# Cross attention of two quantised layers: queries and keys turned by TensorE and kept in fp32, four heads in four row groups, one mask addition and one maximum for each unit

**Trace summary.** How to read it: one execution, slowest core, us unless ns; L and a number is a source line. 1 busy time by engine, 2 the same in 40 slices (tenths; PEclk the granted TensorE clock), 3 DMA queues, 4 the chain that set the end, 5 groups by cost and what they waited for, 6 DMA issues and landing times.

```text
span 960.2 us, 14343 instructions; the slowest of 8 cores (950.4 to 960.2 us)
## 1 busy us (share of the span) xinstructions
PE 711.9 (74%) x5288; PEld 390.1 (41%) x5288; DVE 692.1 (72%) x1381; ACT 546.3 (57%) x813; POOL 306.5 (32%) x301
## 2 busy tenths in 40 slices
PE   0376699999979975767876266646788678688877
PEld 0245333333323343645653124435233455355645
DVE  6868688888989558688875869756797665655452
ACT  4746268888758852746774236647366445244543
POOL 4846000000720307335752645446007323100000
PEclk9987589999979966678787557858598667666969
DMA  8100400000000040030010000220000510300000
GB/s 231 44 1 1 111 1 2 2 1 1 1 1 2 1 106 1 1 84 1 1 44 14 10 28 0 87 75 1 1 2 1 107 43 1 97 17 26 1 1 13
DMA packets 13927, 27.84 MB, mean 29 GB/s; under 512 B 834, under 2 KB 10018, under 8 KB 13602
## 3 DMA queue, kind: packets, MB, share of 16 engines
q1 hardware_dynamic: 13858, 26.93, 10.8%
HBM read 26.61 MB, written 0.32 MB: 28 GB/s over the span
## 4 chain that ended last, share of the span: by engine, by line
PE 42%; DVE 28%; ACT 7%; issue 5%; POOL 4%; DVEq 4%; POOLq 3%; ACTq 0%
PE ps L1212 7%; PE ps L1184 7%; DVE mx L1834 6%; PE ps L1160 5%; PE ps L1111 3%; PE ps L1119 3%; PE ps L1295 3%; DVE arena L1936 2%; DVE mx L1939 2%; PE ps L1173 2%; DVE q L1730 1%; PE ps L1309 1%; POOL xs L674 1%; PE ps L1528 1%; DVE arena L2098 1%
## 5 line engine op out<-in xcount | busy, mean ns | idle before, releaser
L1834 DVE TENSOR_REDUCE mx<-ps 128x1 f32<-128x1024 f32 x160 | 193.7, 1218 | 32.0 <-PE ps L1160 32.0
L908 ACT ACTIVATE work<-ps 128x512 f32<-128x512 f32 x320 | 186.0, 594 | 51.7 <-PE ps L1184 46.6
L1184 PE MATMUL ps<-arena 112*128 112x512 bf16 (+1 forms) x384 | 124.6, 360 | 3.2 <-ACT arena L926 2.2
L1212 PE MATMUL ps<-work,values 128*32 128x256 f32 (+2 forms) x1344 | 109.9, 399 | 0.8 <-ACT oT L934 0.5
L1160 PE MATMUL ps<-arena 112*128 112x512 bf16 x320 | 104.0, 413 | 7.6 <-DVE mx L1834 4.6
L1119 PE MATMUL ps<-ident,stk 128*112 128x128 bf16 x640 | 61.4, 274 | 40.1 <-DVE stk L1765 25.8
L1111 PE MATMUL ps<-weights,work 96*128 96x288 bf16 (+5 forms) x276 | 77.2, 446 | 17.3 <-DVE arena L2098 10.5
L1119 PEld LDWEIGHTS ps<-ident,stk 128*112 128x112 bf16 x640 | 56.5, 178 | 49.6 <-DVE stk L1765 32.4
L1184 PEld LDWEIGHTS ps<-arena 112*128 112x128 bf16 x384 | 35.3, 99 | 82.0 <-issue 38.2
L784 POOL TENSOR_TENSOR arena<-arena,mx 128x1232 f32<-128x1232 f32 x20 | 45.1, 2256 | 57.7 <-DVE mx L1939 57.3
L926 ACT ACTIVATE arena<-ps 2x512 bf16<-2x512 bf16 (+2 forms) x44 | 30.6, 695 | 56.6 <-PE ps L1173 56.6
(11 more groups left out here) (219 smaller groups left out, 1463.9 us busy)
## 6 DMA issues: line engine op xcount, KB each, us to landing
arena<-in_wrows_dram SPq DMA_DIRECT2D x5, 648.0 KB, 7.7
stk<-in_wrows_dram SPq DMA_DIRECT2D x5, 648.0 KB, 9.8
bias_row<-in_bias_dram SPq DMA_DIRECT2D x2, 1584.0 KB, 12.8
arena<-in_wctxT_dram SPq DMA_DIRECT2D x2, 1296.0 KB, 10.9
sw_row<-weight_scales_dram SPq DMA_DIRECT2D x2, 864.0 KB, 5.3
weights<-in_wfc_dram SPq DMA_DIRECT2D x4, 432.0 KB, 9.8
sw_row<-weight_scales_dram SPq DMA_DIRECT2D x2, 720.0 KB, 4.3
arena<-in_wkvT_dram SPq DMA_DIRECT2D x2, 648.0 KB, 6.0
```

Of the source, the lines that this page charges most:

```text
L908: act.activation(probs[0:kn, slot, half * 512:(half + 1) * 512], ps[0:kn, half, :], ACT.Exp).then_inc(at.exp_done, 1)
L1184: ins = pe.matmul(ps[0:kn, half, (q % 2) * SQ:(q % 2) * SQ + w], kk[0:SK, h, k0:k0 + kn], qstk[0:SK, h, q0:q0 + w], start=True, stop=True)
L1212: ins = pe.matmul(ps[32 * q:32 * q + VW, 6, o0:o0 + SQ], value_columns(vals, kn, kt, units[i].block(q)[0]), probs[0:kn, slot, q * SQ:(q + ...
L1834: dve.tensor_reduce(mx[:, j, i, 0:1], src, AX.X, ALU.max).then_inc(at.pass1_free, 1)
```

**Starting point.**

| | before |
|---|---|
| time, median of 3 runs | 960.89 us (959.7 to 961.21) |
| profiled execution, its own time | 962.0 us |
| its span, slowest core | 960.2 us (cores 950.4 to 960.2) |
| PE busy | 711.9 us (74%) |
| DVE busy | 692.1 us (72%) |
| ACT busy | 546.3 us (57%) |
| GpSimd busy | 306.5 us (32%) |
| granted TensorE clock, cores | 0.797 to 0.814 of full speed |

**Task.**

```python
# layers 0 and 1 (B=2, 1024 tokens, C=288, H=16 heads of D=18, context S2=154); quant_act: int8 rows, scale s
h = layer_norm(x, ln2_g, ln2_b, 1e-05)
q8, s, sm = quant_act(h)
q = quant_linear(q8, s, sm, wq2, bq2).reshape(b, n, H, D)   # acc * (s * sw) + b, sw: scale of each output column
k = (cond @ wk2.T + bk2).reshape(b, t, H, D)
v = (cond @ wv2.T + bv2).reshape(b, t, H, D)
a = attn(q, k, v, mask[:, None, :, :])                      # softmax(q k / sqrt(D) + mask) v
a8, sa, sma = quant_act(a)
x = x + quant_linear(a8, sa, sma, wo2, bo2)
```

**Patch.** The queries are no longer computed by tile but turned at once: for each group of four heads and each 512 tokens, PE multiplies the weights (as the stationary operand, 32 columns for each head) with the turned int8 activations, so that head r of the group lands on partitions 32r to 32r+17. DVE multiplies by the scale of the tokens (spread over all partitions by small matmuls), ACT multiplies by the scale of the weights and adds the bias, both now a value for each partition. The scales of the weights in that order are loaded by four small transfers. The keys are computed turned as well, with one addition of the bias. Both stay in fp32, and the stacks of the cross attention are gone. A unit is now four heads of 256 queries in both layers; its eight score matmuls are fp32 with 18 rows, in four row groups, into four PSUM banks. DVE adds the mask to all 1232 columns in one instruction. The turned probabilities use two banks in four pieces, which ACT copies at step s for unit s-2.

```diff
+class FourHeads:
+    def __init__(self, g, pair):
+        self.g, self.pair = g, pair
+    def outputs(self, attn):
+        cols = attn[:, QT * self.pair:QT * (self.pair + 1), NB * self.g * D:NB * (self.g + 1) * D]
+        return dims(cols, "p a (q d) -> p q a d", q=NB)
...
+        turned_bias = sb("turned_bias", [P, 2, 2 * NB])
+        turned_sw = sb("turned_sw", [P, 2, NB])
...
+        kT = dims(kreg[:, 0:NB * S2], "p (g s) -> p g s", g=NB)
         o = H * S2 // 2
         MK = S2 // 2
         masked = dims(kreg[:, o:o + 4 * NT * S2], "p (j t s) -> p j t s", j=4, t=NT)
-        o += 4 * NT * S2
+        o += 3 * NT * S2
+        token_scale = kreg[:, o:o + S]
...
+        qT = [dims(qreg[:, o:o + NB * S], "p (g n) -> p g n", g=NB),
+              dims(stk_mem[:, 2 * H * SK:2 * H * SK + NB * SQ], "p (g n) -> p g n", g=NB)]
...
+                if part == 0:
+                    turned = scratch[0, O_Q2:O_O2].rearrange("(g r d) -> r d g", g=NB, r=NB)
+                    for r in range(NB):
+                        sp.dma_start(turned_sw[32 * r:32 * r + D, l, :], turned[r], allow_slow_non_contiguous=True).then_inc(turned_sw_loaded, 16)
...
-                if l == 0:
-                    pool.wait_ge(wt_ready, WP)
-                    restore_stacks()
-                for t in range(nt):
-                    pool.wait_ge(st_q2.acc_free, g0 + t + 3)
-                    pool.tensor_tensor(prod[:, t % 2, 0:C], prod[:, t % 2, 0:C], bias_row[:, O_Q2:O_Q2 + C], ALU.add)\
-                        .then_inc(st_q2.x_ready, 1)
...
-                scale_rows(l * 5 + 2, hbuf, ("cross", l))
-                for kt in range(2):
-                    keys_mid("cross", l, kt)
-                for step in range(nt + 2):
...
+                scale_rows(l * 5 + 2, hbuf)
+                for k in range(q_groups[l * 5 + 2]):
+                    w = min(4, nt) * P
+                    act.wait_ge(at_cross.scale_mm, 2 * l + k + 1)
+                    act.activation(token_scale[:, k * 512:k * 512 + w], ps[:, 3, 0:w], ACT.Copy).then_inc(at_cross.scale_ready, 1)
+                act.wait_ge(turned_sw_loaded, (l + 1) * NB * 16)
+                act.wait_ge(bias_scaled, l + 1)
+                for b, (g, half) in enumerate(q_blocks[l]):
+                    w = min(4, nt) * P
+                    block_of = qT[l][:, g, half * 512:half * 512 + w]
+                    act.wait_ge(at_cross.q_scaled, q_block_base[l] + b + 1)
+                    act.activation(block_of, block_of, ACT.Identity, bias=turned_bias[:, l, g:g + 1],
+                                   scale=turned_sw[:, l, g:g + 1]).then_inc(at_cross.q_ready, 1)
                 def step(s, unit, count, on):
                     at = at_cross
-                    if on(3):
-                        j = (s - 3) % 2
-                        act.wait_ge(at.pv_done, count(3) + 1)
-                        for kt in range(2):
-                            act.wait_ge(at.et_ready, 2 * count(3) + kt + 1)
-                            act.activation(probs[0:MK, 2 * j + kt, :], dims(ps[0:MK, 2 * kt:2 * kt + 2, :], "p a n -> p (a n)"),
-                                           ACT.Copy).then_inc(at.probs_ready, 1)
                     if on(4):
                         act.wait_ge(at.pv_done, count(4) + 3)
                         act.wait_ge(at.otr_ready, count(4) + 1)
                         act.activation(oT[:, 0:256], ps[:, 6, 0:256], ACT.Copy).then_inc(at.ot_ready, 1)
+                    if on(2):
+                        j = (s - 2) % 2
+                        act.wait_ge(at.pv_done, count(2) + 1)
+                        for b in range(4):
+                            act.wait_ge(at.et_ready, 4 * count(2) + b + 1)
+                            act.activation(probs[0:MK, 2 * j + b // 2, (b % 2) * 512:(b % 2 + 1) * 512], ps[0:MK, 4 + b % 2, :],
+                                           ACT.Copy).then_inc(at.probs_ready, 1)
                     if on(1):
                         slot = (s - 1) % 4
                         act.wait_ge(at.less_ready, count(1) + 1)
...
+            def cross_keys_and_values():
+                for g in range(NB):
+                    for c in range(CT):
+                        for r in range(NB):
+                            o0 = (NB * g + r) * D
+                            pe.matmul(ps[32 * r:32 * r + VW, 4 + g // 2, 256 * (g % 2):256 * (g % 2) + S2], wkv[:, c, o0:o0 + VW],
+                                      ctxT_sb[:, c, :], start=(c == 0), stop=(c == CT - 1), skip_group_check=True)
+                for kt, (k0, kn) in enumerate(at_cross.key_tiles):
+                    for c in range(CT):
+                        ins = pe.matmul(ps[0:kn, 6 + kt, 0:C], ctxT_sb[:, c, k0:k0 + kn], wkv[:, c, C:2 * C],
+                                        start=(c == 0), stop=(c == CT - 1))
+                ins.then_inc(at_cross.keys_mm, 1)
+            def spread_token_scales(l, k):
+                pe.wait_ge(scale_ready, q_group_base[l * 5 + 2] + k + 1)
+                if k:
+                    pe.wait_ge(at_cross.scale_ready, 2 * l + k)
+                for t in range(min(4, LAYER_TILES[l])):
+                    ins = pe.matmul(ps[:, 3, t * P:(t + 1) * P], sc[:, 4 * k + t:4 * k + t + 1].to_broadcast([P, P]), identf[:, :],
+                                    start=True, stop=True)
+                ins.then_inc(at_cross.scale_mm, 1)
+            def turned_queries(l, b):
+                g, half = q_blocks[l][b]
+                tiles = min(4, LAYER_TILES[l])
+                if b < 4:
+                    pe.wait_ge(at_cross.keys_ready, l + 1)
+                else:
+                    pe.wait_ge(at_cross.q_scaled, q_block_base[l] + b - 3)
+                for c in range(CT):
+                    k = KQ if c == CT - 1 else KC
+                    for r in range(NB):
+                        o0 = O_Q2 + (NB * g + r) * D
+                        ins = pe.matmul(ps[32 * r:32 * r + VW, 4 + b % 4, 0:tiles * P], w1T[0:k, c, o0:o0 + VW],
+                                        dims(q8T[0:k, c, 4 * half:4 * half + tiles], "p t n -> p (t n)"),
+                                        start=(c == 0), stop=(c == CT - 1), skip_group_check=True)
+                ins.then_inc(at_cross.q_mm, 1)
...
-            def cross_attend(n0, units):
+            def cross_attend(l, n0, units):
                 at = at_cross
-                qstk = queries_of(units)
-                def pass1(unit, n, step):
-                    pe.wait_ge(at.pass1_free, n * at.steps + step + 1)
-                    for k in range(2):
-                        h, t = unit.tile(2 * step + k)
-                        ins = pe.matmul(ps[:, 4 + step % 2, 256 * k:256 * k + S2], qstk[0:SK, h, t * P:(t + 1) * P],
-                                        kstk2[0:SK, h, 0:S2], start=True, stop=True)
+                def scores(unit, n):
+                    pe.wait_ge(at.pass1_free, n + 1)
+                    pe.wait_ge(at.q_ready, q_block_base[l] + q_blocks[l].index((unit.g, unit.pair // 2)) + 1)
+                    for a in range(QT):
+                        t = QT * unit.pair + a
+                        for r in range(NB):
+                            ins = pe.matmul(ps[:, r, 256 * a:256 * a + S2], qT[l][32 * r:32 * r + D, unit.g, t * P:(t + 1) * P],
+                                            kT[32 * r:32 * r + D, unit.g, :], start=True, stop=True)
                     ins.then_inc(at.pass1_ready, 1)
+                def turn_probs(slot, n, b):
+                    k0, kn = at.key_tiles[b // 2]
+                    if n * 4 + b >= 2:
+                        pe.wait_ge(at.probs_ready, n * 4 + b - 1)
+                    for i in range(4):
+                        ins = pe.transpose(ps[0:kn, 4 + b % 2, i * P:(i + 1) * P], masked[:, slot, 4 * (b % 2) + i, k0:k0 + kn], identf[:, :])
+                    ins.then_inc(at.et_ready, 1)
                 def step(s, unit, count, on):
-                    if on(-1):
-                        pass1(unit(-1), count(-1), 0)
-                        pass1(unit(-1), count(-1), 1)
                     if on(2):
                         pe.wait_ge(at.e_ready, count(2) + 1)
-                        for kt, (k0, kn) in enumerate(at.key_tiles):
-                            if on(3):
-                                pe.wait_ge(at.probs_ready, 2 * count(3) + kt + 1)
-                            for t in range(NT):
-                                ins = pe.transpose(ps[0:kn, 2 * kt + t // 4, (t % 4) * P:(t % 4 + 1) * P],
-                                                   masked[:, (s - 2) % 4, t, k0:k0 + kn], identf[:, :])
-                            ins.then_inc(at.et_ready, 1)
+                        turn_probs((s - 2) % 4, count(2), 0)
+                        turn_probs((s - 2) % 4, count(2), 1)
                     if on(-1):
-                        pass1(unit(-1), count(-1), 2)
-                        pass1(unit(-1), count(-1), 3)
```

(125 more changed lines are left out.)

58 lines of the change are left out of this document (5 added, 53 removed).

**Outcome.** New time over old: 0.9864, so faster.

| | before | after |
|---|---|---|
| time, median | 960.74 us (4 runs) | 947.78 us (4 runs) |
| ratio to before | | 0.9864 (95% interval 0.9845 to 0.9884) |
| span of the profiled execution, slowest core | 960.2 us | 946.1 us |
| span, median core | 956.2 us | 939.4 us |

A forecast was written before the change was run, and what follows sets the result against it. Layer 0 was bound by about 26.5 us of query hand-overs, then units limited by PE and DVE alternately. 961 - 18 + 6 = 949, layer 1's 3 gives 946, moved to 948 us for loads; 932 to 962 in eight of ten.

The forecast's parts named there:

- the two main terms: Layer 0: units start about 18 us earlier after the query stage; sixteen units give back about 0.4 us each, 6 us.
- The query stage of layer 0: Before layer 0's units: eight blocks at 0.65 us of DVE, 8 to 9 us with ramp; units start about 18 us earlier.
- closed loop: Cross attention units: exponential, turns, scores, last copy and hand-overs form a loop without slack, so units get no shorter.
- the price of that loop: Per unit: 6.1 to 6.4 us at full clock, sixteen turns taken as 3.41 us; some 6.6 us with slower stretches.
- Layer 1 was to gain 3 us net: Layer 1, with a quarter of the tiles and units, gives about 3 us more.
- DVE's saving is off the path: In a unit DVE loses four additions (1.9 us) for one of about 1.4 us, without shortening the path.
- The 2 us added for the small loads of the weight scales: Ahead of the weight scales: extra small loads move the forecast from 946 to 948 us.
- The rival for a slower kernel: Units: row groups do not overlap, clock often halves turns; loop 7.7 us, 24 us given back, about 966 us; slower 0.13.

**Why the prediction was right.**

The main cause of the gain is the shorter query stage: from the end of the self attention to the first mask addition layer 0 takes 52.2 us in place of 72.7 us and layer 1 32.4 us in place of 37.8 us, in sum 25.9 us less. The units give 7.8 us back (3.3 and 4.5) and the rest of the kernel 1.5 us, which leaves 16.6 us on the median core; the time is that of the slowest core, and there it is 13 us. The forecast was 948 us, the measurement 947.78 us. The direction and the two main terms were right, but that the number fits so closely is luck: single terms were off and cancelled.

- The query stage of layer 0 was to save 18 us, by eight blocks of 0.65 us on DVE. It saved 20.5 us. The blocks followed each other every 0.65 us, and from the first query matmul to the first mask addition passed 7.2 us in place of the 8 to 9 us forecast. The mechanism held: with the new queries and the old order of the units the first mask addition still came 53.0 us after the self attention, against 72.7 us before.
- The units were to be set by a closed loop: ACT takes the next exponential only after copying the turned probabilities of the unit before, and PE turns a unit only after its exponential. That loop is there: with the exponential put ahead of the copies and nothing else changed the kernel took 940.26 us, the 16 units of layer 0 91.6 to 95.3 us on one die in place of 101.2, and the four of layer 1 28.4 us in place of 31.1. With half of the products left out, which stand outside the loop, a unit at the low clock still took 7.05 us. But in layer 0 it is the limit for part of the units only: in the chain of waits of the slowest core it stands up to 409 us, then PE alone to 436 us (7.45 us a unit), then DVE alone to 468.7 us (4.7 us a unit for six units).
- The step that failed is the price of that loop, "6.1 to 6.4 us at full clock". The 3.41 us for sixteen turns, taken from a row of before, were turns at the 1.2 GHz level; at the 2.4 GHz level sixteen take 1.83 us (rows below). The loop is 7.05 us at the 1.2 GHz level, where its parts are 0.59 us for the last copy, 1.13 for the exponential, 1.99 and 1.94 for the turns and 1.34 for the scores, which had been put at 0.6 to 0.8. At the 2.4 GHz level a unit took 4.7 us, and there the loop alone is not what sets it: DVE was busy 4.57 us of a unit's 4.73 us and ACT 4.46 us, and with the loop opened the shortest units at this level still took 4.6 to 4.7 us. The mean came out near the forecast only because five or six of fifteen periods in a row ran at the low level. Layer 0 gave back 3.3 us, not 6.
- Layer 1 was to gain 3 us net. It gained 0.9: 5.4 us in the query stage, less 4.5 us in its four units, three of whose periods (7.1, 5.7, 4.4 us) are the loop in the open, where before they were 3.3, 4.3 and 4.1 us. Its units were taken as a quarter of layer 0's. But before the change layer 0's units, which carry the weights of the next layer, followed each other at 5.6 us on average (core 1) and layer 1's, which carry none, at 3.9 us, so the same loop cost layer 1 more.
- "DVE's saving is off the path" did not hold for the middle of layer 0, where the chain of waits is DVE alone for 32 us. With the mask added in four instructions DVE needed 4.88 us a unit there in place of 4.68 us, and the units of layer 0 were 1.9 us longer. The saving is small, but it is on the path.
- The 2 us added for the small loads of the weight scales do not show: up to the end of the first self attention the kernel after was 0.5 us shorter, between the layers 0.3 us longer. About as much, 1.7 us, came in the last stretch, for which the sum had no term.
- The rival for a slower kernel, row groups that do not overlap, did not happen: eight fp32 score matmuls in four row groups took 1.34 us at the low clock. It was a real danger. With the new queries but the scores taken two row groups at a time, in the old order of the units, PE was busy with them for 41.5 us in place of 17.9 us in layer 0, and the kernel took 970.82 us.

Sixteen turns in the chain of waits of the kernel before, core 1, at the higher level, and two stretches that hold sixteen turns each, one at either level (the granted clock is the last figure but two):

```profile
506.41 1.83 PE ps L1295 x16
```

```profile
446.20:449.60 3.40, 3.40 (x18) 3.34 (x18) 1.55 (x5) 3.02 (x4) 3.24 (x4) 0.50 0.00 0
...
506.40:508.20 1.80, 1.80 (x21) 1.64 (x21) 0.88 (x3) 1.67 (x3) 0.43 (x2) 1.00 0.00 0
```

The last stretch, whose code did not change, took 142.5 to 142.7 us before and 142.5 to 147.8 us after. In the kernel after, on core 0 the granted clock from 900 to 920 us was 0.57, on core 1 0.73, and core 0 ended that stretch 3.7 us later. The time is that of the slowest core, so this is in the result and was in no term of the sum. What decides which cores get which clock there is left open.

**What to carry to other kernels.**

Read the granted clock beside a row before taking its duration into a sum, and price a loop at both levels. When a copy moves one step earlier in a software pipeline, look at what stands behind it in its engine's queue: if that is what the next round of the copy's producer waits for, the pipeline has become a loop. Here the small fp32 matmuls paid only when they filled all four row groups at once (17.9 us of PE against 41.5 us for the same work in two groups at a time), and the layout of a unit was chosen for that. Before a saving is called off the path, look at the chain at both levels of the clock: the limit went from the loop to PE and then to DVE within one layer.

**What was not expected of the hardware.**

- The granted clock stayed at 0.50 for 35 us while PE was busy 8.2 to 10.0 of 10 us (core 0, 400 to 435 us), then rose to 1.00 with PE busy 9.1 of 10 us. The Trainium skill, "TensorE: Matmul & The Clock Gate", in Part 1 on the clock gate, says that activity releases the throttle; this trace agrees only in that the clock rose in the end, and what released it after 35 us is not shown.
- Taking PE work away made the kernel slower: with half of the products left out it took 953.72 us against 947.78 us, and on core 0 the low clock lasted to about 450 us in place of 435 us. With the exponential put ahead of the copies the clock rose about 25 us earlier. In layer 0, and in the last stretch, whose code no edit touched, variants of this kernel differed by 3 to 6 us together with their granted clock, and only the stretches show it.
